# Gathering raw rows of x for the first 14 edge tiles of a two-layer graph network

### What is the reference?

```python
h = maximum(layernorm(x), 0)
x_t = mlp2(h, W1n, b1n, W2n, b2n)               # per node, 64 -> 128 -> 64, leaky 0.1
e_t = mlp2(edge_attr, W1e, b1e, W2e, b2e)       # per edge, 32 -> 64 -> 64
agg = segment_sum(x_t[src] * e_t * dp_scale, dst)
x = x + layernorm(h + agg * res_w) * gamma + beta

h = maximum(layernorm(x), 0)
m = relu(concat([h[dst], h[src] - h[dst]]) @ W1 + b1) @ W2 + b2
x = x + where(isfinite(segment_max(m, dst)), segment_max(m, dst), 0)
```

### What does the change do?

GpSimd gathers the rows of the first 14 tiles from `x` itself, beginning as soon as their indices are in, into a ring of 14 buffers (two are the old `got_sb`, twelve lie in `agg_sb` and `first_sb`). For these tiles LayerNorm, ReLU and the node MLP are computed on the gathered rows, tile by tile. Later tiles are gathered from `node_table` as before, tile t once tile t-14 has been consumed. The node stage has one pipeline step less (`NCH + 1` in place of `NCH + 2`), squares on ScalarE, and stores through two staging halves of `agg_sb`; the splitting of `dst` into `hi_sb` and `lo_sb`, whole in that stage before, is cut in three parts, of which two come after the one-hots of tiles 0 and 1. Layer 1 is as before.

```diff
+        ring = [got_sb[0][:, :], got_sb[1][:, :]] + [agg_sb[:, ...] for i in range(7)] + [first_sb[:, ...] for i in range(5)]
+        raw_hT = msg_sb
+        raw_hid = [act_sb, sb("raw_hid1", [P, SC])]
...
+            sp.dma_start(idx_all[:, 0:GT * HT], src_streams[:, 0:GT * HT]).then_inc(idx0_in, 16)
             for ch in range(NCH):
...
-            pool.wait_ge(table_stored, 32 * NCH)
+            def gather0(t, k, g, q, last=False):
+                if isinstance(t, int) and t < GT:
+                    gather_raw(t)
+                    if t == GT - 1:
+                        table_done(pool, NCH)
+                    return
+                pool.wait_ge(idx_ready, t - (GT - 1))
+                pool.wait_ge(xT_done, t - (GT - 1))
+                pool.nop(nofuse=True)
...  (8 indirect DMAs from node_table into ring[q])
+            pool.wait_ge(idx0_in, 16)
-            supertiles(pool, lambda t, u, k, last=False: gather(node_table, idx_ready, xT_done, got_in, t, k))
+            groups(pool, gather0)
...  (ScalarE)
+            def raw_square(t):
+                act.wait_ge(raw_dve, KRD * t + 3)
+                act.activation(raw_sq[:, :], ring[t], ACT.Square).then_inc(raw_act, 1)
+            def raw_relu(t):
+                act.wait_ge(raw_dve, KRD * t + 4)
+                act.activation(raw_sd, raw_sum, ACT.Sqrt, bias=eps_sb[:, :], scale=1.0 / D).then_inc(raw_act, 1)
+                act.wait_ge(raw_dve, KRD * t + 6)
+                act.activation(ring[t], ring[t], ACT.Relu).then_inc(raw_act, 1)
+            def raw_tile(t):
+                act.activation(raw_hT[:, :], bank[2 + k][:, :], ACT.Copy).then_inc(raw_copied, 1)
+                if t:
+                    rows_copy(t - 1, (t - 1) // 2, 1 - k, back_done, stored, rows_ready)
+                    act.wait_ge(xT_done, t)
+                for s in range(2):
+                    act.wait_ge(raw_mm1, 2 * t + s + 1)
+                    act.activation(raw_hid[s][:, :], bank[3 - k][:, :], ACT.Identity, bias=b1n_sb[:, :]).then_inc(raw_lin, 1)
+                edge_hid(t + 1)
+                if t + 1 < GT:
+                    raw_square(t + 1)
+                    raw_relu(t + 1)
+                edge_out(t + 1)
...  (TensorE)
+            def raw_tile(t):
+                k = t % 2
+                pe.wait_ge(raw_act, KRA * t + 3)
+                if t >= 2:
+                    pe.wait_ge(msg_done, t - 1)
+                transpose_rows(2 + k, gathered(ring[t])).then_inc(raw_tp, 1)
+                if t:
+                    back(t - 1, 1 - k, run_done, rows_ready, back_done)
+                    pe.wait_ge(msg_done, t)
+                pe.wait_ge(raw_copied, t + 1)
+                pe.matmul(bank[3 - k][:, :], W1n_sb[0:D, :], raw_hT[0:D, :], start=True, stop=True).then_inc(raw_mm1, 1)
...
+                mask(sel01, 4, k).then_inc(mask_done, 1)
+                pe.wait_ge(raw_lin, 2 * t + 1)
+                pe.matmul(bank[3 - k][:, :], W1n_sb[D:P, :], raw_hT[D:P, :], start=True, stop=True).then_inc(raw_mm1, 1)
+                edge_hid(t + 1, (t + 1) // 2, 1 - k)
+                pe.wait_ge(raw_act_done, 2 * t + 1)
+                pe.matmul(bank[2 + k][:, :], W2n_pad[:, 0, :], raw_hid[0][:, :], start=True, stop=False)
+                pe.wait_ge(raw_act_done, 2 * t + 2)
+                pe.matmul(bank[2 + k][:, :], W2n_pad[:, 1, :], raw_hid[1][:, :], start=False, stop=True).then_inc(xT_done, 1)
+                edge_out(t + 1)
+                histogram(t, HT)
...  (VectorE)
+            def norm(dst, src, total, dev, square, dve_sem, D0, act_sem, A0, n, beside):
+                V.tensor_reduce(total, src, AX_X, ALU.add)
+                V.tensor_scalar(total, total, 1.0 / D, None, ALU.mult)
+                V.tensor_tensor(dst, src, total.unsqueeze(2).broadcast_to(n), ALU.subtract)
+                beside()
+                dve.wait_ge(act_sem, A0 + 1)
+                V.tensor_reduce(total, square, AX_X, ALU.add)
+                dve.wait_ge(act_sem, A0 + 2)
+                V.reciprocal(dev, dev)
+                V.tensor_tensor(dst, dst, dev.unsqueeze(2).broadcast_to(n), ALU.mult)
...  (in layer0 of VectorE; scan_and_hot is the scan of tile t and the leaky step of edge_hidden(t + 1))
+                if raw:
+                    for s in range(2):
+                        dve.wait_ge(raw_lin, 2 * t + s + 1)
+                        leaky(raw_hid[s], raw_act_done)
...
+                if raw_next:
+                    raw_norm(t + 1, scan_and_hot)
+                else:
+                    scan_and_hot()
                 n = H_LAST if last else HT
                 one_hot(hot_hi, hi_sb, t, n, NP)
                 one_hot(hot_lo, lo_sb, t, n, NC)
```

More of the change, by code:

```diff
@@ L19 @@
 GB = 4
+GT = 14
 EPS = 1e-5
@@ L47, in build @@
     H_LAST = HC - HT * (ST - 1)
+    GR = ST // GT
+    assert GT % 2 == 0 and ST > GT * GR
     assert NC * NP == N and 2 * HC <= NC * D and NC % CH == 0 and CH == 5 * GB and HC * P == E
@@ L136, in build @@
         scales = sb("scales", [NP, 2])
-        idx_sb = [sb(f"idx_sb{i}", [P, HT], I32) for i in range(2)]
+        idx_sb = [sb(f"idx_sb{i}", [P, HT], I32) for i in range(GT)]
         got_sb = [sb(f"got_sb{i}", [P, J * 2 * D]) for i in range(2)]
+        ring = [got_sb[0][:, :], got_sb[1][:, :]] + [agg_sb[:, 2 * CH * D + i * SC:2 * CH * D + (i + 1) * SC] for i in range(7)] \
+            + [first_sb[:, HC + 75 + i * SC:HC + 75 + (i + 1) * SC] for i in range(5)]
+        assert len(ring) == GT and 2 * J * D == SC
+        raw_sq = sb("raw_sq", [P, SC])
         attr_sb = [sb(f"attr_sb{i}", [2 * EA, SC]) for i in range(2)]
@@ L151, in build @@
         act_sb = sb("act_sb", [P, SC])
-        node_const_in = sem("node_const_in")
+        raw_hT = msg_sb
+        raw_hid = [act_sb, sb("raw_hid1", [P, SC])]
+        node_w_in, b2n_in, pad_ready, idx0_in = sem("node_w_in"), sem("b2n_in"), sem("pad_ready"), sem("idx0_in")
+        raw_dve, raw_act, raw_tp, raw_copied, raw_mm1, raw_lin, raw_act_done = [
+            sem("raw_" + s) for s in ("dve", "act", "tp", "copied", "mm1", "lin", "leaky")]
         const_in, dst_in, idx_in = sem("const_in"), sem("dst_in"), sem("idx_in")
@@ L201, in supertiles, with groups, staged, table_done @@
             body(ST - 1, ST // 2, 0, True)
+        def groups(eng, body):
+            for q in range(GT):
+                body(q, q % 2, 0, q)
+            with eng.Fori(1, GR) as g:
+                for q in range(GT):
+                    body(g * GT + q, q % 2, g, q)
+            for q in range(ST - GR * GT):
+                body(GR * GT + q, q % 2, GR, q, GR * GT + q == ST - 1)
+        def staged(q, n):
+            c0 = (q // GPC % 2) * CH + q % GPC * GB
+            return blocks(agg_sb, c0, n)
+        def table_done(eng, chunks):
+            for k in range(2):
+                eng.wait_ge(table_stored[k], 32 * ((chunks + 1 - k) // 2))
         def blocks(t, c0, n=CH):
@@ L448, in relu_chunk, with square_chunk @@
[L448 to L450 removed]
+            for s in range(2):
+                act.dma_start(b2n_col[s * D:(s + 1) * D, :], b2n.rearrange("(n a) -> n a", a=1)).then_inc(b2n_in, 16)
+            act.dma_start(b2n_row[:, :], b2n.partition_broadcast(NP)).then_inc(b2n_in, 16)
+            def square_chunk(ch, dve_sem, d0, act_sem):
+                act.wait_ge(dve_sem, d0 + 3)
+                act.activation(blocks(sq_sb, 0), blocks(h_sb, ch * CH), ACT.Square).then_inc(act_sem, 1)
@@ L467, in _ @@
             act.wait_ge(dve_ready, 3)
-            for step in range(NCH + 2):
-                if step == 2:
-                    act.wait_ge(node_const_in, 16 * N_NODE_CONSTS)
+            for step in range(NCH + 1):
+                if step == 1:
+                    act.wait_ge(node_w_in, 16 * N_NODE_CONSTS)
                 for g in range(GPC):
-                    if step >= 2:
-                        n0_group((step - 2) * GPC + g)
+                    if step < NCH and g == 2:
+                        relu_chunk(step, n0_dve, K0D * step, n0_act)
+                    if step >= 1:
+                        n0_group((step - 1) * GPC + g)
+                    if step < NCH and g == 0:
+                        square_chunk(step, n0_dve, K0D * step, n0_act)
                     if step < NCH and g == 1:
                         deviation(n0_dve, K0D * step, n0_act)
-                    if step < NCH and g == 2:
-                        relu_chunk(step, n0_dve, K0D * step, n0_act)
+                    if step == NCH and g == 3:
+                        raw_square(0)
+                    if step == NCH and g == 4:
+                        raw_relu(0)
             def rows_copy(t, u, k, back, store_sem, ready):
@@ L592, in n0_second @@
                     at = (c % 2) * 2 * NP + (c // 2) * NP
-                    last = pe.matmul(bank[6 + q % 2][0:NP, c * D:(c + 1) * D], hid_n_sb[q % 2][:, at:at + NP], W2n_sb[:, :],
```

(129 more changed lines are left out.)

171 lines of the change are left out of this document (78 added, 93 removed).

### What did one profiled run look like?

How to read it: one execution, slowest core, us unless ns; L and a number is a source line. 1 busy time by engine, 2 the same in 40 slices (tenths; PEclk the granted TensorE clock), 3 DMA queues, 4 the chain that set the end, 5 groups by cost and what they waited for, 6 DMA issues and landing times.

```text
span 8400.8 us, 80139 instructions
## 1 busy us (share of the span) xinstructions
PE 5341.3 (64%) x15268; PEld 2661.3 (32%) x15268; DVE 3573.5 (43%) x4599; ACT 1780.7 (21%) x2876; POOL 6224.8 (74%) x6572
## 2 busy tenths in 40 slices
PE   6777777777777777777435555555555555555551
PEld 4333333333333333333212222222222222222220
DVE  5555555555555555555623333333333333333333
ACT  2111111111111111111112222222222222222220
POOL 2777777777777777777777777777777777777776
PEclk9655555555555555555555555555555555555555
DMA  2333333333333333333112222222222222222221
GB/s 79 92 92 92 92 92 92 92 92 92 92 92 92 92 92 92 92 92 92 52 54 79 79 79 79 79 79 79 79 79 79 79 79 79 79 79 79 79 79 51
DMA packets 475777, 695.67 MB, mean 83 GB/s; under 512 B 141072, under 2 KB 142764, under 8 KB 475504
## 3 DMA queue, kind: packets, MB, share of 16 engines
q1 hardware_dynamic: 265390, 480.09, 16.8%
q0 software_dynamic: 209792, 215.25, 12.3%
q10 hardware_dynamic: 578, 0.13, 0.0%
HBM read 373.74 MB, written 321.17 MB: 83 GB/s over the span
## 4 chain that ended last, share of the span: by engine, by line
POOL 60%; issue 26%; DMA 5%; PE 5%; DVE 3%; POOLq 1%; ACT 0%; SPq 0%; DVEq 0%; ACTq 0%
POOL got_sb L390 58%; DMA got_sb<-node_table,idx_sb 5%; PE psum L613 3%; POOL agg_sb L418 1%; POOL first_rows L411 1%; PE psum L593 0%; POOLq L198 0%; DVE idx_sb L856 0%; PE psum L582 0%; PE psum L609 0%; POOL agg_sb L403 0%; DVE psum L792 0%; DVE h_sb L789 0%; DVE psum L785 0%; DVE h_sb L796 0%
## 5 line engine op out<-in xcount | busy, mean ns | idle before, releaser
L390 POOL DMA_INDIRECT got_sb<-node_table,idx_sb x6256 | 5916.1, 946 | 2041.4 <-issue 1853.7
L613 PE MATMUL psum<-ident,got_sb 128*128 128x128 f32 x3128 | 871.1, 434 | 2037.6 <-DMA got_sb<-node_table,idx_sb 2037.6
L613 PEld LDWEIGHTS psum<-ident,got_sb 128*128 128x128 f32 x3128 | 560.3, 217 | 2714.7 <-issue 1378.0
L638 PE MATMUL psum<-hid_sb,W2e_sb 128*128 128x512 f32 x782 | 810.6, 1140 | 603.6 <-DVE hid_sb L799 603.6
L996 DVE TENSOR_TENSOR_SCAN first_sb<-psum,first_sb,eT_sb 128x512 f32<-128x512 f32 x390 | 500.2, 1283 | 1040.1 <-ACT eT_sb L541 1040.1
L613 PE MATMUL psum<-ident,run_sb 128*128 128x128 f32 x3128 | 829.6, 421 | 2.1 <-DVE run_sb L1015 2.1
L1003 DVE TENSOR_TENSOR hid_sb<-first_sb,psum 128x512 f32<-128x512 f32 x391 | 268.8, 688 | 1314.8 <-PE psum L613 1314.8
L634 PE MATMUL psum<-attr_sb,W1e_sb 64*128 64x512 f32 x782 | 808.9, 1136 | 4.9 <-DMA attr_sb<-in_attr_streams 4.9
L736 PE MATMUL psum<-act_sb,W_sb 128*128 128x512 f32 x782 | 748.7, 1061 | 0.1
L484 ACT ACTIVATE rows_sb<-psum 128x512 f32<-128x512 f32 x782 | 459.9, 588 | 1274.3 <-PE psum L613 1274.3
L547 ACT ACTIVATE act_sb<-hid_sb 128x512 f32<-128x512 f32 x391 | 246.0, 629 | 2141.8 <-DVE hid_sb L1003 2141.8
(11 more groups left out here) (141 smaller groups left out, 3834.6 us busy)
## 6 DMA issues: line engine op xcount, KB each, us to landing
scan_rows<-rows_sb SPq DMA_DIRECT2D x782, 256.0 KB, 2.1
got_sb<-node_table,idx_sb POOLq DMA_INDIRECT x6256, 2.4
first_rows<-zeros SPq DMA_DIRECT2D x391, 256.0 KB, 2.1
first_sb<-first_rows SPq DMA_DIRECT2D x391, 256.0 KB, 2.6
attr_sb<-in_attr_streams SPq DMA_DIRECT2D x391, 128.0 KB, 2.6
seg_sb<-same_row SPq DMA_DIRECT2D x1564, 1.0 KB
node_table<-agg_sb SPq DMA_DIRECT2D x10, 560.0 KB
agg_sb<-scan_rows,last_idx POOLq DMA_INDIRECT x200, 2.4
```

The lines of the kernel that those rows point to most:

```text
L390: pool.indirect_dma_start(got_sb[k][:, (2 * j + s) * D:(2 * j + s + 1) * D], None, table, bass.IndirectOffsetOnAxis(ap=idx_sb[k][:, s * J ...
L613: last = pe.transpose(bank[b][:, j * P:(j + 1) * P], rows(j), ident[:, :])
L638: pe.matmul(bank[1][:, :], W2e_sb[:, :], hid_sb[:, :], start=True, stop=True).then_inc(e_mm, 1)
```

### How fast was the old version?

| what | us |
|---|---|
| median of 3 runs | 8385.85 |
| profiled execution, its own time | 8402.75 |
| profiled execution, its span | 8400.8 |
| last node rows added on VectorE, start (L807) | 132.72 |
| first indirect gather of layer 0, start (L390) | 137.78 |
| next gathers of layer 0, start to start | 1.25 |
| POOL busy, span | 6224.8 (74%) |
| PE busy, span | 5341.3 (64%) |
| DVE busy, span | 3573.5 (43%) |

### Faster or slower?

New time over old: 1.0018, so close to no change.

The changed kernel takes 8401.15 us, the median of 18 runs (8397.98 to 8403.33), against 8386.08 us before (18 runs, 8384.97 to 8387.49). The ratio is 1.0018, with a 95% interval of 1.0011 to 1.0025: slower by 15.1 us, which is 0.18%.

The account below looks back on a forecast made before the run. GpSimd's gathers bound layer 0, but raw tile 13, ending at 140 + 13 x 22.7 = 435 us, starts tile 27's gather 27 us later: 8385.85 + 27 = 8413 us. Predicted 8410 us, range 8372 to 8438.

Parts of the forecast that it names:

- The prediction's mechanism: Layer 0: 14 tiles gathered during the node stage, worth up to 133 us; tile 27's gather then waits for raw tile 13.
- GpSimd is never held again: Layer 0 after tile 27: consumers need 9.1 us a tile against 10.0 for gathers, so the 27 us difference stays.
- The raw cycle: Processing of one raw tile in layer 0: a serial loop over VectorE and TensorE, 22.7 us a tile.
- VectorE's part: Raw tile's message, LayerNorm, ReLU, one-hots and index copy on VectorE: together 8.2 us a tile.
- TensorE's part: Raw tile, in program order: histogram 1.1 us, transposes 2.2, five matmuls 10.4, plus 0.8 waiting for ScalarE.
- matmul times are equal at either clock: TensorE's matmuls in the raw tiles: 2.07 us each, as seen at 201 us and at 1005 us.
- The node stage's end: Stage before layer 0's tiles: ends near 117 us, from 133 less a pipeline step and the moved splitting.
- The first raw message: Start of the raw stage in layer 0: the first raw tile was forecast to end at 140 us.
- 13 cycles: Raw tiles 1 to 13 in layer 0: 13 x 22.7 us after 140, so raw tile 13 ends at 435.
- the case that was held likeliest: Whole kernel's time: slower than before by more than 0.2%, chance 0.60.
- the middle case: Whole kernel's time: within 0.2% of the kernel before, chance 0.26.
- The other side that was named: Raw tiles: cycle near TensorE's busy 16.3 us, raw tile 13 ends at 352, kernel 8330 us; faster had 0.14.

### Why was the prediction right, and where its terms were not?

The kernel became slower by 15.1 us (8386.08 to 8401.15). The main cause: GpSimd, whose gathers every 1.25 us set the pace of the kernel, started 134 us earlier, but the ring lets tile 27's gather start only when raw tile 13 has been consumed. VectorE took that tile's result at 419.3 us, and the gather started at 420.9, where it had started at 408.0 before. The number that shows it: when the raw processing alone was left out and the early gathers were kept, that gather came 129.1 us earlier and the kernel took 129.4 us less.

- The prediction's mechanism was this one: early gathers are worth up to 133 us, and the last raw tile gives them back. It held. With the raw tiles' LayerNorm left out, that gather came 49.7 us earlier, and so did the kernel. With only the ring, the loops and the new node stage, and no early gather, the first gather started 14.2 us later and the kernel took 12.0 us more than before (8398.6), so ring and loops themselves cost nothing per tile.
- "GpSimd is never held again" after tile 27 was right: its gaps between gathers stay at 0.3 us. Tiles 27 to 50 took 231.5 us, 1.9 more than with the ring alone; with raw rows gathered and not processed they took 231.6, so raw processing is not the cause.
- The raw cycle was put at 22.7 us and was 19.2 on average. VectorE's part was nearly right, 8.2 forecast and 8.0 measured. TensorE's part was 14.5 forecast and 11.6 measured in a cycle of 19.6 us. 2.1 us of that is one matmul too many in a sum that took them all one after another: the second half of the first layer (rows 64 to 127 of the array) and the edge layer (rows 0 to 63) run side by side, both through in 2.1 us. The page "TensorEngine Tiling (Array Packing)" of the Trainium skill says in "Key Properties" that different tiles can run in parallel; the trace agrees, with starts 0.1 us apart. The remaining 0.8 us is mostly overlap of neighbours: a transpose group of 1.08 us is followed by the next after 0.87 us.
- That matmul times are equal at either clock was read from two rows of the kernel before, and did not hold in the raw stage. There a matmul pair took 1.1 us in some cycles and 2.1 in others, so that the cycles vary between 18.5 and 19.6 us; that is the last 0.4 us between 19.6 and the mean of 19.2.
- The node stage's end was put at 117 us and was 151.6, later than the 132.7 of before. This step failed outright: it counted one pipeline step less as time saved, and did not ask in which order ScalarE takes the new work. Square and ReLU stood ahead of copies that TensorE waits for, and each step took 27.3 us in place of 21.4. With the two put behind those copies, and the node stage's sums moved from PSUM to SBUF in the same edit, the node stage ended at 123.3 us and the kernel took 8374.5 us, 14.5 less than the kernel before it ran beside. So the node stage decided the sign; that it was the order, and not the place of the sums, is argued from VectorE's unchanged times and not shown by a run of its own.
- The two errors are opposite. The first raw message came at 169.5 us, not at 140 (29.5 late), and 13 cycles took 250 us, not 295 (45 short). That 8410 lies near 8401 is in part luck, the cancelling of two misses. So is the side: the case that was held likeliest, slower by more than 0.2% (0.60), did not come; 0.18% lies in the middle case, which had 0.26.

The other side that was named, a raw cycle of 16.3 us because VectorE's part hides behind matmuls, did not occur: taking LayerNorm out of VectorE shortened a cycle with equal matmul times from 19.6 to 16.4 us.

### What carries over to other kernels?

Starting the bottleneck engine earlier is worth only what its consumers can take in by the end of the prefetch. Write down when the last slow consumer frees its buffer, and compare it with the old start of the transfer that waits for it. Here the first raw tile was through at 169.5 us, 13 more cycles of 19.2 us end at 419, and the old start was 408: the whole lead was gone. Shortening a serial cycle that is run 13 times pays 13 times, and in an in-order engine an instruction that waits must not stand ahead of one that another engine waits for.

### What did the runs show of the hardware?

- A gather's descriptors are held up by a VectorE tensor_tensor whose two inputs both lie in SBUF: 1.70 and 2.20 us in place of 0.94, each time until 0.8 us after that instruction's end. In the changed kernel itself a gather took 3.79 us beside such an instruction of 3.41 us on `same_sb` (at 139.21 and 138.39 us). With LayerNorm's sums between the layers, 20 values a partition, in SBUF in place of PSUM, the stretch between the layers took 283.0 us in place of 260.8, and moving them back brought the 22 us in again. The page "SBUF — State Buffer" of the Trainium skill, in "SBUF: two separate sides", says that a VectorE instruction with two SBUF inputs and a GpSimd instruction that reads SBUF shut each other out; the trace agrees for these gathers, whose indices lie in SBUF, and the gather issued during a tensor_reduce took its normal 0.94 us.
- TensorE's granted clock told the pace of a matmul in one stage and not in another. In the raw stage of the changed kernel a float32 matmul of 128x512 took 1.13 us at 166.85 us, where the granted clock was 1.00 (2.4 GHz), and 2.08 at 185.24, where it was 0.50 (1.2 GHz). It fell at about 174 us, after TensorE had been busy for 20.00 of the 20 us up to 140 us, 7.75 of the 10 up to 170 and 0.36 of the 4 up to 174. From 500 to 4000 us it was 0.50 before and 1.00 in the kernel with the ring alone, and yet the same matmul took 2.07 and 2.08 us at 1000 us, and the gathers of tiles 50 to 390 took 3401.6 and 3395.1 us, within 0.2%.
